# Three banks for transposed scores and one for value products in a two-layer attention kernel

## The edit

Each attention's PSUM is divided anew: three banks for transposed scores in place of two, one bank for value products in place of two. So a transposed score unit waits for the subtraction of the unit three before, not two. A head's first value product waits until the head before has been copied out, where it waited for the head before that. In the slots whose value product is a head's first unit (slot % 3 == 2), all of its passes now come behind the max products, where all but the last came ahead of them. Products made once between the layers, which used the value banks, use the score banks.

```diff
+T_BANKS = 3
...
-        self.scores_t_ps = ctx.enter_context(nc.psum_tensor(f"{name}_scores_t_ps", [P, 2, SEQ], F32))
-        self.pv_ps = ctx.enter_context(nc.psum_tensor(f"{name}_pv_ps", [P, 2, SEQ], F32))
+        self.scores_t_ps = ctx.enter_context(nc.psum_tensor(f"{name}_scores_t_ps", [P, T_BANKS, SEQ], F32))
+        self.pv_ps = ctx.enter_context(nc.psum_tensor(f"{name}_pv_ps", [P, SEQ], F32))
...
-    at_least(pe, at.lo_done, n * UNITS + k - 1)
+    at_least(pe, at.lo_done, n * UNITS + k + 1 - T_BANKS)
...
-        pe.matmul(at.scores_t_ps[:, k % 2, col:col + width], key[0:STACK_ROWS, h, kt * P:kt * P + P],
+        pe.matmul(at.scores_t_ps[:, k % T_BANKS, col:col + width], key[0:STACK_ROWS, h, kt * P:kt * P + P],
...
             if j == 0:
-                at_least(pe, at.pv_copied, n * GH + h - 1)
+                at_least(pe, at.pv_copied, n * GH + h)
...
-        mm = pe.matmul(at.pv_ps[0:at.vcols, h % 2, kt * P:SEQ], at.value[:, kt, g * GH + h, :],
+        mm = pe.matmul(at.pv_ps[0:at.vcols, kt * P:SEQ], at.value[:, kt, g * GH + h, :],
...
                     if slot >= 2:
                         value_needed(b, g, slot - 2)
-                        pv_unit(pe, at, b, g, slot - 2, slice(0, -1))
+                        pv_unit(pe, at, b, g, slot - 2, slice(0, 0 if slot % 3 == 2 else -1))
                     elif not first:
                         pv_unit(pe, at, *group(b, g, -1), UNITS - 2 + slot, slice(0, -1))
                     if not (last and g == GROUPS - 1):
                         for k in score_share(slot):
                             score_unit(pe, at, *group(b, g, 1), k)
                     if slot >= 2:
-                        pv_unit(pe, at, b, g, slot - 2, slice(-1, None))
+                        pv_unit(pe, at, b, g, slot - 2, slice(0 if slot % 3 == 2 else -1, None))
```

More of the change, by code:

```diff
@@ L264, in score_t_unit @@
         pe.wait_ge(at.shifted, n * 16 + 16)
-    at_least(pe, at.lo_done, n * UNITS + k - 1)
+    at_least(pe, at.lo_done, n * UNITS + k + 1 - T_BANKS)
     q, key = at.q_stack[g % 2], at.k_stack[g % 2]
     for i, (kt, col, width) in enumerate(KEY_MAJOR[j]):
-        pe.matmul(at.scores_t_ps[:, k % 2, col:col + width], key[0:STACK_ROWS, h, kt * P:kt * P + P],
+        pe.matmul(at.scores_t_ps[:, k % T_BANKS, col:col + width], key[0:STACK_ROWS, h, kt * P:kt * P + P],
                   q[0:STACK_ROWS, h, kt * P:SEQ], start=(i == 0), stop=False, skip_group_check=True)
-    pe.matmul(at.scores_t_ps[:, k % 2, 0:DIAGONAL[j]], eye_bf[:, :], colmask[:, 0:DIAGONAL[j]],
+    pe.matmul(at.scores_t_ps[:, k % T_BANKS, 0:DIAGONAL[j]], eye_bf[:, :], colmask[:, 0:DIAGONAL[j]],
               start=False, stop=True, skip_group_check=True).then_inc(at.score_t_ready, 1)
@@ L278, in exp_unit @@
     at_least(act, at.pv_done, u + 1 - at.ring)
-    act.activation(at.prob_hi[:, k % at.ring, 0:w], at.scores_t_ps[:, k % 2, 0:w], ACT.Exp, scale=SCALE)
-    act.activation(at.scores_t_ps[:, k % 2, 0:w], at.scores_t_ps[:, k % 2, 0:w], ACT.Exp,
+    act.activation(at.prob_hi[:, k % at.ring, 0:w], at.scores_t_ps[:, k % T_BANKS, 0:w], ACT.Exp, scale=SCALE)
+    act.activation(at.scores_t_ps[:, k % T_BANKS, 0:w], at.scores_t_ps[:, k % T_BANKS, 0:w], ACT.Exp,
                    scale=SCALE).then_inc(at.exp_done, 1)
@@ L286, in lo_unit @@
     dve.wait_ge(at.exp_done, u + 1)
-    dve.tensor_tensor(at.prob_lo[:, k % at.ring, 0:w], at.scores_t_ps[:, k % 2, 0:w], at.prob_hi[:, k % at.ring, 0:w],
+    dve.tensor_tensor(at.prob_lo[:, k % at.ring, 0:w], at.scores_t_ps[:, k % T_BANKS, 0:w], at.prob_hi[:, k % at.ring, 0:w],
                       ALU.subtract).then_inc(at.lo_done, 1)
@@ L315, in pv_copy @@
         at_least(act, at.gathered, n * 48)
-    act.activation(at.pv_raw[0:at.vcols, h, :], at.pv_ps[0:at.vcols, h % 2, :], ACT.Copy).then_inc(at.pv_copied, 1)
+    act.activation(at.pv_raw[0:at.vcols, h, :], at.pv_ps[0:at.vcols, :], ACT.Copy).then_inc(at.pv_copied, 1)
 PROJECTIONS = (((6, 9), (9, 12)), ((6, 10), (9, 12)), ((4, 8), (8, 12)), ((4, 8), (8, 12)))
@@ L1483, in value_weights_hi @@
                 for c in range(KC):
-                    act.activation(vw_split[:, 0, c, :], at.pv_ps[:, c // 2, (c % 2) * VW:(c % 2 + 1) * VW], ACT.Copy,
+                    act.activation(vw_split[:, 0, c, :], at.scores_t_ps[:, c // 2, (c % 2) * VW:(c % 2 + 1) * VW], ACT.Copy,
                                    scale=lnw[:, 0, c:c + 1]).then_inc(w_hi, 1)
@@ L1638, in spread_heads @@
                     dve.tensor_copy(wo_a[rows, :, h * RANK:(h + 1) * RANK],
-                                    at.pv_ps[rows, 0, 0:TT * RANK].rearrange("p (t r) -> p t r", t=TT)).then_inc(wo_a_copied, 1)
+                                    at.scores_t_ps[rows, 0, 0:TT * RANK].rearrange("p (t r) -> p t r", t=TT)).then_inc(wo_a_copied, 1)
             def low_a_lo():
@@ L1650, in value_weights_lo @@
                     dve.wait_ge(w_hi, KC + c // 2 * 2 + 2)
-                    dve.scalar_tensor_tensor(out=vw_split[:, 1, c, :], in0=at.pv_ps[:, c // 2, (c % 2) * VW:(c % 2 + 1) * VW],
+                    dve.scalar_tensor_tensor(out=vw_split[:, 1, c, :], in0=at.scores_t_ps[:, c // 2, (c % 2) * VW:(c % 2 + 1) * VW],
                                              scalar=lnw[:, 0, c:c + 1], in1=vw_split[:, 0, c, :], op0=ALU.mult,
@@ L1831, in output_times_a @@
                     for c in range(KC):
-                        mm = pe.matmul(at.pv_ps[:, 0, t * RANK:(t + 1) * RANK], stage[:, c, t * P:t * P + P], a_full[:, c, :],
+                        mm = pe.matmul(at.scores_t_ps[:, 0, t * RANK:(t + 1) * RANK], stage[:, c, t * P:t * P + P], a_full[:, c, :],
                                        start=(t == 0 and c == 0), stop=(c == KC - 1), skip_group_check=True)
@@ L1841, in merge_values @@
                     for t in range(TT):
-                        mm = pe.matmul(at.pv_ps[:, c // 2, (c % 2) * VW + t * GH * RANK:(c % 2) * VW + (t + 1) * GH * RANK],
+                        mm = pe.matmul(at.scores_t_ps[:, c // 2, (c % 2) * VW + t * GH * RANK:(c % 2) * VW + (t + 1) * GH * RANK],
                                        wv_stage[:, t, c * P:c * P + P], wo_a[:, t, :], start=(c % 2 == 0 and t == 0),
```

## The computation

```python
# first layer: 16 heads of 32, causal, rotary Q and K, LoRA adapter by batch on Wq, Wk, Wv, Wo
Q, K, V = multilora(x, Wq, Aq, Bq), multilora(x, Wk, Ak, Bk), multilora(x, Wv, Av, Bv)
scores = einsum('bhqd,bhkd->bhqk', rope(Q), rope(K)) / sqrt(32)
attn = softmax(where(causal, scores, -inf))
x = layernorm(x + multilora(einsum('bhqk,bhkd->bhqd', attn, V), Wo, Ao, Bo))
# second layer
attn = attention(rmsnorm(x, ln1_w), Wq, Wk, Wv, Wo)          # 16 heads, causal, no rotation
mod = 0.1 * tanh(attn @ A)
h = rmsnorm(x, ln2_w)
gate = silu(h @ W_in.T + mod * (h @ A) @ B)
x = layernorm(x + x + (gate * (h @ W_up.T)) @ W_down.T)
```

## Where the time went without the edit

| | |
|---|---|
| median of 3 runs | 2867.98 us (2865.66 to 2870.93) |
| the profiled execution's own time | 2867.43 us, span 2865.5 us, mean granted clock 0.969 |
| TensorE busy | 2647.2 us, 92% of the span |
| VectorE busy | 1579.3 us, 55% |
| ScalarE busy | 1337.0 us, 47% |
| stretch 300 to 500 us (first attention) | PE 193.54, DVE 155.39, ACT 151.12 of 200 us |
| stretch 1150 to 1350 us (second attention) | PE 187.24, DVE 154.01, ACT 133.56 of 200 us |

### Profiler output for the unedited kernel

One profiled execution on the slowest core, in us unless ns is written; L12 is line 12 of the kernel. 1 busy time (PEld: TensorE's weight loads), 2 busy tenths in 40 slices (PEclk: granted clock), 3 DMA queues, 4 the chain that ended last, 5 costly groups with the idle time before them and its releaser, 6 DMA issues. The chain is left out here.

```text
span 2865.5 us, 40925 instructions
## 1 busy us (share of the span) xinstructions
PE 2647.2 (92%) x13584; PEld 2021.4 (71%) x13584; DVE 1579.3 (55%) x4310; ACT 1337.0 (47%) x2755; POOL 646.9 (23%) x528
## 2 busy tenths in 40 slices
PE   5999999999658999999999976999999999999998
PEld 4777777777446667666666644888888888888886
DVE  4778777787635787787777753222222333333333
ACT  2777777777624666666666653211111321111111
POOL 5456556665220222222212111000000000000000
PEclk8999999999779999999999987999999999999999
DMA  5566556665534555555555424211111221111100
GB/s 140 104 145 141 134 131 145 150 142 117 148 97 107 118 120 119 128 128 106 123 141 98 109 54 158 68 46 46 51 54 45 90 69 46 46 45 45 45 30 30
DMA packets 173898, 276.44 MB, mean 96 GB/s; under 512 B 29204, under 2 KB 53524, under 8 KB 173076
## 3 DMA queue, kind: packets, MB, share of 16 engines
q1 hardware_dynamic: 170772, 260.58, 37.7%
q0 software_dynamic: 2304, 12.58, 1.3%
q10 hardware_dynamic: 640, 1.05, 0.1%
HBM read 97.04 MB, written 42.99 MB: 49 GB/s over the span
## 5 line engine op out<-in xcount | busy, mean ns | idle before, releaser
L2289 DVE TENSOR_TENSOR c_product<-c_up_ps,c_gate 128x512 f32<-128x512 f32 x128 | 88.6, 692 | 653.3 <-PE c_up_ps L2355 653.3
L2343 PE MATMUL c_gate_ps<-c_h_split,c_w_split 128*128 128x512 f32 x1536 | 380.5, 396 | 22.9 <-DVE c_w_split L2241 22.9
L2327 PE MATMUL c_down_ps<-c_w_split,c_product_split 128*128 128x512 f32 x1536 | 379.3, 396 | 0.0
L2355 PE MATMUL c_up_ps<-c_h_split,c_w_split 128*128 128x512 f32 x1536 | 378.1, 394 | 0.0
L2343 PEld LDWEIGHTS c_gate_ps<-c_h_split,c_w_split 128*128 128x128 f32 x1536 | 289.2, 188 | 95.1 <-issue 24.6
L2355 PEld LDWEIGHTS c_up_ps<-c_h_split,c_w_split 128*128 128x128 f32 x1536 | 287.9, 187 | 70.5
L2327 PEld LDWEIGHTS c_down_ps<-c_w_split,c_product_split 128*128 128x128 f32 x1536 | 288.5, 188 | 69.0
L2213 ACT ACTIVATE c_gate<-c_gate_ps 128x512 f32<-128x512 f32 x128 | 76.7, 599 | 493.1 <-PE c_gate_ps L2350 493.1
L279 ACT ACTIVATE b_prob_hi<-b_scores_t_ps 128x384 fp32r<-128x384 f32 (+1 forms) x384 | 200.3, 522 | 213.7 <-PE b_scores_t_ps L270 192.2
L287 DVE TENSOR_TENSOR a_prob_lo<-a_scores_t_ps,a_prob_hi 128x384 fp32r<-128x384 f32 (+1 forms) x384 | 225.5, 594 | 133.4 <-ACT a_scores_t_ps L280 131.8
L287 DVE TENSOR_TENSOR b_prob_lo<-b_scores_t_ps,b_prob_hi 128x384 fp32r<-128x384 f32 (+1 forms) x384 | 226.7, 594 | 123.2 <-ACT b_scores_t_ps L280 121.7
(11 more groups left out here) (206 smaller groups left out, 4802.4 us busy)
## 6 DMA issues: line engine op xcount, KB each, us to landing
a_q_stack<-a_q_split SPq DMA_DIRECT2D x192, 128.0 KB, 3.5
a_k_stack<-a_k_split SPq DMA_DIRECT2D x192, 128.0 KB, 3.5
b_q_stack<-b_q_split SPq DMA_DIRECT2D x192, 128.0 KB, 3.2
b_k_stack<-b_k_split SPq DMA_DIRECT2D x192, 128.0 KB, 3.6
c_h_stage<-h_t SPq DMA_DIRECT2D x16, 1024.0 KB, 6.2
c_res<-x SPq DMA_DIRECT2D x16, 1024.0 KB, 5.5
c_w_stage<-in_mlp_w POOLq DMA_DIRECT2D x16, 768.0 KB, 4.5
stage<-in_x_t SPq DMA_DIRECT2D x8, 1024.0 KB, 6.6
```

The costliest lines, as they stand in the source:

```text
L2289: dve.tensor_tensor(product[:, bank, :], up_ps[:, bank, :], gate[:, bank, :], ALU.mult).then_inc(product_done, 1)
L2327: mm = pe.matmul(down_ps[:, t, :], product_split[:, kt % 2, a, t * P:t * P + P], w_split[:, w, kt, 2 * KC * P:], start=(kt == 0 and i == 0 ...
L2343: pe.matmul(gate_ps[:, bank, :], w_split[:, w, ft, c * 2 * P:c * 2 * P + P], h_split[run.pair][:, a, c, :], start=(c == 0 and w == 0 and a ...
L2355: mm = pe.matmul(up_ps[:, bank, :], w_split[:, w, ft, c * 2 * P + P:(c + 1) * 2 * P], h_split[run.pair][:, a, c, :], start=(c == 0 and w = ...
```

## On the chip

Slower: a run takes 1.6% more time than it did.

The changed kernel took 2915.74 us (median of 4 runs, 2912.27 to 2917.53) against 2869.16 us before: a ratio of 1.0162, 95% interval 1.0145 to 1.018. It is slower by 46.6 us. The span of the profiled execution grew from 2865.5 to 2913.4 us.

What follows compares the result with a forecast made beforehand. TensorE was taken to set the pace in the attention layers, stopped mostly by waits on the subtraction. At most 50 us won, less 32 us for the copy, gave about 18 us less: 2850 us, range 2825 to 2878.

Steps and rivals of the forecast that it cites:

- what bounds the layers, and where the wait goes: Attention layers: TensorE sets the pace; its waits on the subtraction (41.3 and 44.5 us idle) start later, at the value product.
- the gain of the third score bank: Both attention layers: about 170 waits on the subtraction, each at most 0.3 us shorter, 50 us won as an upper figure.
- the price of the copy: A head's first value product waits for ScalarE's copy of the head before: 0.25 us in half of 256 heads, 32 us lost.
- The slot taken as the pattern: One profiled slot: copy from 1523.22 to 1523.79 us, product at 1523.22; even 0.36 us later it would wait about 0.2 us.
- The strongest way to the other side: ScalarE late to the copy in most heads, 0.3 us each: 77 us lost against 50 won, about 2895 us; slower 0.22.
- the order: In one slot of three, max products also fit in front of the value product: 0.36 us to the next pass.
- where the time changes: The gain of about 18 us was to come mostly in the first attention layer, where projections behind the products hide the copy.

## Afterwards

### Why the prediction was wrong

The forecast was 18 us faster (2850 us, range 2825 to 2878); the kernel became 46.6 us slower, 2915.74 us.

**The main cause** is the single value bank. With one bank a head's first value product on TensorE must wait until ScalarE has copied the head before out of PSUM; with two it waits for a copy made three slots earlier. One value bank in place of two, and nothing else, took the kernel from 2868 to 2953 us. The two bank changes together, in the old order of the value passes, took 2949 us, and the same kernel with the copy replaced so that no value product waits for it 2856 us. So that one wait costs about 90 us (93 by these two runs).

**Right: what bounds the layers, and where the wait goes.** The forecast said that the wait on the subtraction would not vanish but move from the score unit to the value product behind it. In the changed kernel no score unit waits for a subtraction any more, and the waits of value products on it are 52.6 us, where 87.3 us stood before in both places.

**Mis-sized: the gain of the third score bank.** It was put at up to 50 us, 0.3 us for each of about 170 waits. The trace of the kernel before counts 133, 48 in the first layer and 85 in the second. With the wait on the copy taken away, three score banks were 14.3 us faster than two (2855.70 and 2869.95 us), about 0.1 us for each of them. The waits on the subtraction fell there from 87.4 to 66.0 us: most of the wait moved, as forecast, and less of it was won than forecast. Beside the single value bank no gain can be measured: 2953 us with two score banks, 2949 with three.

**The step that failed: the price of the copy.** It was put at 32 us, 0.25 us in half of the 256 heads, from one slot in which the copy would be about 0.2 us late. The wait cost 93 us in the old order of the value passes. The trace of the kernel before already held more: the copy ended after the start of the value product that would now need it in 160 heads, by 142.5 us in all, 0.89 us each. In the trace of the new order with two banks of each kind these were 128 heads and 101 us, 0.79 us each. So half of the heads was not far off, and 0.25 us was too little by a factor of three. The slot taken as the pattern is a mild one, and in the changed kernel its value product waits for no copy. In that kernel 77 heads wait, 1.02 us in the mean and up to 4.2 us.

**What makes the copy late.** Nearly all the waits stand in front of two of a group's four heads. At the last head (35 waits, 28.9 us) ScalarE is a unit behind: it first waits for the row maxima that TensorE turns into rows, and then other work stands ahead of the copy. In the slot looked at, TensorE had ended the head at 470.39 us, and the copy began at 472.83, behind two small weight splits, a projection, two exponentials and an input split. The Trainium skill, "TensorE: Matmul & The Clock Gate", section "Architectural detail: the array is 16× 32×32, not 1× 128×128", says that ScalarE takes its instructions strictly in order, while TensorE may pull weight loads ahead. The trace agrees: the copy sat for 2.44 us behind work that did not concern it. At the second head (36 waits, 42.3 us) it is often a transfer: 18 of the copies, with 19.9 us, had to wait until a DMA had read the previous group out of the buffer that they write. The forecast had no term for that.

**The strongest way to the other side had the right mechanism and the wrong numbers.** It gave 2895 us: 77 us lost to a late copy, 0.3 us in most heads, against 50 us won. The waits on the copy were 78.9 us in the changed kernel; that the two sums are close is luck, as they are 1.02 us in 77 heads, and little was won against them.

**Left unpriced: the order.** Putting a head's first value passes behind the max products was counted only as 0.36 us more before the wait, though max products stand in the slots of only two of a group's four heads. By itself the order is harmless (2863.70 against 2868.13 us), and beside the single bank it gives back 33 us (2949 to 2916). Without it the change would have cost nearly twice as much.

**Wrong: where the time changes.** The forecast had the gain mostly in the first layer, where projections would hide the copy. The first attention lost about 29 us, the second about 22.

**Not cured by the copy's place in ScalarE's order.** With the copy put right behind the exponentials of the slot before, the time was 2916 us, the same; put ahead of them it was 2929 us, and ScalarE then stood for 202 us waiting for TensorE to end the head. In both, ScalarE also stood longer for the transfer out of the buffer that the copy writes: 40.2 and 102.2 us, where it was 20.5 in the changed kernel. No place that was tried takes the price away, and a second buffer for the copied heads was not tried.

### What to carry to other kernels

Before an accumulator's second PSUM bank is given away, sum over all heads of the trace how long after the next use of the bank its reader is done. One slot would not do: here it said 0.2 us, and the mean of the late heads was 0.89. Look also at what the reader itself waits for: here it was its own order of work, and a transfer out of the buffer that it writes. A bank further up the pipeline moves a wait to the next consumer of the same result, and gains only what of the work can run in the meantime: here 14 us of 87 us of waits. If a single accumulator bank is a must, put work that needs neither the bank nor the copy between two heads, as the max products here, which was worth 33 us.

### What the runs showed that was not expected

A wait on several semaphores can change its name without changing its cause: with the copy moved, the waits shown as on the copy fell from 78.9 to 35.1 us, those shown as on the subtraction rose from 52.6 to 80.7 us, and the time stayed at 2916 us. In the slot looked at, copy and subtraction ended within 0.1 us of each other (377.10 and 377.19 us) behind the same exponentials, and the product needed only the copy. And TensorE's idle sum is no measure of a kernel's time by itself: in the run with the copy ahead of the exponentials its idle time was 24.6 us shorter than in the changed kernel (260.6 and 285.2 us of the spans), while the span was 10 us longer.
